# First attention of a four-block image kernel: head norms in 32 rows, position rows over two queues, head sums by additions, other work moved behind the scores

**Trace summary.** How to read it: one execution, slowest core, us unless ns; L and a number is a source line. 1 busy time by engine, 2 the same in 40 slices (tenths; PEclk the granted TensorE clock), 3 DMA queues, 4 the chain that set the end, 5 groups by cost and what they waited for, 6 DMA issues and landing times.

```text
span 194.8 us, 3119 instructions; the slowest of 8 cores (191.0 to 194.8 us)
## 1 busy us (share of the span) xinstructions
PE 160.4 (82%) x1198; PEld 99.5 (51%) x1198; DVE 139.9 (72%) x300; ACT 104.9 (54%) x223; POOL 35.3 (18%) x63
## 2 busy tenths in 40 slices
PE   7786629738599689369979999889999997999964
PEld 2473516413478468156623355334556554776842
DVE  2999999998937999942346599759999981320461
ACT  4756037206125939324245699679999974222350
POOL 4457055700001646500000000000000001400000
PEclk9999985975859969958999999987999999999987
DMA  5313980000000000000000000000000000000001
GB/s 132 91 31 67 205 274 18 0 0 3 0 3 3 0 2 0 0 0 0 3 0 2 0 3 0 0 0 3 2 0 3 0 0 0 5 0 0 0 0 54
DMA packets 2851, 4.41 MB, mean 23 GB/s; under 512 B 1426, under 2 KB 2132, under 8 KB 2836
## 3 DMA queue, kind: packets, MB, share of 16 engines
q1 hardware_dynamic: 2688, 4.11, 8.4%
q10 hardware_dynamic: 148, 0.10, 0.2%
HBM read 3.89 MB, written 0.32 MB: 22 GB/s over the span
## 4 chain that ended last, share of the span: by engine, by line
PE 58%; DVE 33%; ACT 4%; issue 3%; POOL 0%; PEldq 0%; DVEq 0%; POOLq 0%
PE PB L1074 16%; PE PB L1065 13%; DVE conv L715 10%; PE PB L1158 5%; DVE half_sum L676 4%; DVE rnorm L655 3%; DVE x L631 2%; PE PB L870 2%; DVE mag L641 2%; PE PB L912 2%; PE PB L1239 2%; PE PB L1025 2%; PE PB L1109 2%; PE PB L966 2%; PE PB L1209 1%
## 5 line engine op out<-in xcount | busy, mean ns | idle before, releaser
L777 DVE TENSOR_SCALAR prob<-t,adder_pack 128x512 f32<-128x512 f32 (+1 forms) x86 | 33.2, 464 | 4.2 <-ACT t L546 4.0
L1074 PE MATMUL PB<-products,adder_pack 128*32 128x512 f32 x104 | 30.6, 624 | 0.4 <-ACT products L534 0.4
L1074 PE MATMUL PB<-prob,adder_pack 128*32 128x512 f32 x152 | 30.8, 624 | 0.0
L534 ACT ACTIVATE products<-PB,n3a 128x512 f32<-128x512 f32 x52 | 30.2, 822 | 0.5 <-DVE t L816 0.5
L1065 PE MATMUL PB<-prob,adder_pack 128*32 128x512 f32 (+1 forms) x110 | 21.0, 561 | 0.0
L715 DVE SCALAR_TENSOR_TENSOR conv<-hid,ffn_pack,conv 128x256 f32<-128x256 f32 x32 | 20.0, 693 | 0.0
L1065 PE MATMUL PB<-products,adder_pack 128*32 128x512 f32 (+1 forms) x66 | 19.9, 556 | 0.0
L777 DVE TENSOR_SCALAR prob<-t2p,adder_pack 128x512 f32<-128x512 f32 x45 | 18.0, 482 | 2.1 <-PE PB L1065 2.0
L534 ACT ACTIVATE products<-t2p,n2a 128x512 f32<-128x512 f32 x27 | 17.0, 715 | 4.1 <-DVE t2p L807 2.4
L1074 PEld LDWEIGHTS PB<-prob,adder_pack 128*32 128x32 f32 x152 | 12.7, 112 | 7.7 <-DVE prob L777 3.0
L378 POOL COPY x4p<-x 128x256 f32<-128x256 f32 x2 | 0.8, 400 | 81.1 <-ACT x L572 81.1
(11 more groups left out here) (250 smaller groups left out, 294.7 us busy)
## 6 DMA issues: line engine op xcount, KB each, us to landing
late_pack<-in_late SPq DMA_DIRECT2D x1, 864.0 KB, 12.1
ffn_pack<-in_ffn SPq DMA_DIRECT2D x1, 594.0 KB, 6.5
ffw<-in_dw SPq DMA_DIRECT2D x1, 576.0 KB, 8.9
adder_pack<-in_adder SPq DMA_DIRECT2D x1, 407.5 KB, 9.9
attn_pack<-in_attn SPq DMA_DIRECT2D x1, 386.0 KB, 6.0
bias_rows<-in_mask SPq DMA_DIRECT2D x1, 320.0 KB, 6.5
x_raw<-in_x SPq DMA_DIRECT2D x2, 128.0 KB, 3.0
bias_rows<-postab SPq DMA_DIRECT2D x8, 32.0 KB
```

Of the source, the lines that this page charges most:

```text
L534: act.activation(slot[:, 0:PX] if len(src.shape) == 2 else slot, src, ACT.Abs, bias=bias, scale=0.5).then_inc(unit_act, 1)
L777: dve.tensor_scalar(slot[:, 0:PX] if len(src.shape) == 2 and src.shape[-1] == PX else slot, src, w, None, ALU.max).then_inc(unit_dve, 1)
L1074: ins = mm(PB[P1 * j:P1 * j + P1, 3], sel32[:, P1 - 1 - u % P1:2 * P1 - 1 - u % P1], slot, start=False, stop=False, tile_position=(0, P1 * ...
```

**Timings so far.**

- time, median of 3 runs: 196.91 us (196.79 to 197.51)
- the profiled execution's own time: 196.58 us
- its span (slowest core): 194.8 us
- busy in the span: PE / DVE / ACT / POOL: 160.4 / 139.9 / 104.9 / 35.3 us
- VectorE busy from 20 to 40 us of the span: 4.90, 4.97, 4.43 and 4.90 of each 5 us
- granted TensorE clock, 25 to 60 us, in steps of 5 us: 0.81 0.51 1.00 0.67 0.65 0.69 0.62
- sums of exponentials over heads (L676): 8 reductions, 7.7 us, mean 1032 ns

**Reference program.**

```python
x = x + dwconv(x, lpu_w); x_temp = x
x = windows(roll(x, (-4, -4)))                      # 8x8 windows, 64 pixels, 128 channels
q, k, v = heads(x @ qkv_w.T)                        # 16 heads of 8 channels
qn = q / maximum(norm(q), 1e-12); kn = k / maximum(norm(k), 1e-12)
attn = einsum('bhid,bhjd->bhij', qn, kn) * scale
tbl = hard_swish(table @ cpb_w1.T) @ cpb_w2.T
attn = attn + 16.0 * sigmoid(tbl[rpi]) + mask
attn = softmax(attn, axis=1)
o = unwindow(einsum('bhij,bhjd->bhid', attn, v) @ out_w.T)
x = rs1 * x_temp + ln(o, gamma1, beta1)
h = x @ pw1_w.T; h = h + dwconv(h, dw_w)
h = sr_scale * relu(h)**2 + sr_bias
x = rs2 * x + ln(h @ pw2_w.T, gamma2, beta2)        # then blocks 2 (adder), 3 and 4
```

**Modification.**

- Norms: a matmul with every fourth column of the head matrix puts the 32 norms of 32 channels' groups (each twice) into 32 rows, so that both images' square roots, reciprocals and limits are 128x256 in one go; a second set of small matmuls (`spread_norms`) spreads them to the 128 rows. q and k are copied from PSUM to SBUF first (`qk_raw`).
- Position rows: four transfers on SyncE's queue, four on ScalarE's; the feed-forward weights (`ffn`, `dw`) are issued before the table.
- Head sums: `row_sums` and `head_total` add halves, where `head_reciprocal` reduced a strided view.
- VectorE: `exponents`, `signs`, `batch_norms` and `halves` are moved behind the scores, the last to the end of the feed-forward part; the scaling of the first image's probabilities comes after the second image's maxima.
- GpSimd: zeroing `vbd` waits for the gate, zeroing of the six padded buffers for two exponentials; the feed-forward weights `pw2m`, `pw2c`, `wo_mean` go to ScalarE, the bias of `pw2` to TensorE.

```diff
@@ sync
+            sp.dma_start(tiles["ffn"][:, :], dram["ffn"]).then_inc(ffn_in, 16)
+            sp.dma_start(ffw[:].rearrange("p m t o -> p (m t o)"), dram["dw"].partition_broadcast(C)).then_inc(dw_in, 16)
             sp.wait_ge(tab_act, 1)
             sp.dma_start(postab..., tabs...).then_inc(tab_out, 16)
             sp.wait_ge(tab_out, 16)
-            for y in range(WS):
-                sp.dma_start(posraw[y * WS:y * WS + WS, :]..., postab[...]).then_inc(pos_in, 16)
-            sp.dma_start(tiles["ffn"][:, :], dram["ffn"]).then_inc(ffn_in, 16)
-            sp.dma_start(ffw[:]..., dram["dw"].partition_broadcast(C)).then_inc(dw_in, 16)
+            for y in range(0, WS, 2):
+                spread_table(sp, y).then_inc(pos_in, 16)
@@ gpsimd
+            pool.wait_ge(gate_dve, 1)
             pool.memset(vbd[:], 0.0).then_inc(zeroed, 1)
...
-            for t in (x2p, hid, a1x, t2p, x4p, py2):
-                pool.memset(t[:], 0.0).then_inc(zeroed, 1)
...
-            pool.wait_ge(pw2_act, HC + 1)
-            (pw2m, pw2c, wo_mean)
+            pool.wait_ge(exp_act, 2)
+            for t in (x2p, hid, a1x, t2p, x4p, py2):
+                pool.memset(t[:], 0.0).then_inc(zeroed, 1)
+            pool.wait_ge(prob_dve, 2 * B)
@@ scalar
+            act.wait_ge(tab_out, 16)
+            spread_table(act, 1).then_inc(pos_in, 16)
             act.wait_ge(lpu_pe, 1)
             act.copy(x1[:, 0, 0:PX], PB[:, 0, 0:PX]).then_inc(x1_act, 1)
             act.copy(x1[:, 0, PX:PX + SHIFT], PB[:, 0, 0:SHIFT]).then_inc(x1_act, 1)
-            for b in range(B):
-                act.wait_ge(qk_pe, b + 1)
-                act.activation(qk_sq[:, b]..., PB[:, 4 + b]..., ACT.Square).then_inc(sq_act, 1)
-            for b in range(B):
-                act.wait_ge(nrm_pe, b + 1)
-                act.activation(rnorm[:, b], PB[:, 1 + b], ACT.Sqrt).then_inc(nrm_act, 1)
+            for y in range(3, WS, 2):
+                spread_table(act, y).then_inc(pos_in, 16)
+            for b in range(B):
+                act.wait_ge(qk_dve, b + 1)
+                act.activation(qk_sq[:, b], qk_raw[:, b], ACT.Square).then_inc(sq_act, 1)
+            act.wait_ge(nrm_pe, B)
+            act.activation(rnorm[:]..., PB[:, 7, 0:B * C], ACT.Sqrt).then_inc(nrm_act, 1)
...
             exps(0)
+            (pw2m with its means, pw2c)
             exps(1)
@@ vector
-            (mag, exp2, up, raw2, batch norms)
-            normalise(0): reciprocal of rnorm[:, 0] 128x512, qn, kn, two qbd
-            normalise(1): the same of rnorm[:, 1]
+            dve.wait_ge(selt_pe, 1)
+            dve.tensor_scalar(selt[:, :], PB[:, 2, 0:C], 0.5, None, ALU.mult).then_inc(selt_dve, 1)
+            for b in range(B):
+                dve.wait_ge(qk_pe, b + 1)
+                dve.tensor_copy(qk_raw[:, b], PB[:, 4 + b]).then_inc(qk_dve, 1)
+            dve.wait_ge(nrm_act, 1)
+            own.link(dve.reciprocal(rnorm[:], rnorm[:]))
+            dve.tensor_scalar(rnorm[:], rnorm[:], 1.0 / NORM_MIN, None, ALU.min).then_inc(rnorm_dve, 1)
...
+            def row_sums(b):
+                for s in range(2):
+                    dve.wait_ge(exp_act, RG * b + 2 * s + 2)
+                    by = prob[:, b].rearrange("k r p h i -> k r (p h i)")
+                    own.mark(dve.tensor_tensor(head_sums[:, b, s], by[:, 2 * s], by[:, 2 * s + 1], ALU.add))
+            def head_total(b):
+                own.wait()
+                first = head_sums[:, b, 0]
+                by = first.rearrange("k (p h i) -> k p h i", p=2, h=HG)
+                own.link(dve.tensor_tensor(first, first, head_sums[:, b, 1], ALU.add))
+                own.link(dve.tensor_tensor(by[:, :, 0:2], by[:, :, 0:2], by[:, :, 2:4], ALU.add))
+                own.link(dve.tensor_tensor(rsum[:, b]..., by[:, :, 0], by[:, :, 1], ALU.add))
...
             maximum(0, 0)
             maximum(0, 1)
-            (halves of the adder weights)
+            exponents()
+            row_sums(0)
+            head_total(0)
+            maximum(1, 0)
+            maximum(1, 1)
             head_reciprocal(0)
-            probabilities(0, range(0, 1))
-            maximum(1, 0)
-            probabilities(0, range(1, 2))
-            maximum(1, 1)
-            (pw2_sum)
-            head_reciprocal(1)
-            reorder(0)
-            probabilities(1, range(0, 1))
-            probabilities(1, range(1, 2))
+            probabilities(0, range(2))
+            row_sums(1)
+            reorder(0)
+            head_total(1)
+            head_reciprocal(1)
+            probabilities(1, range(2))
             norm1(0)
+            signs()
             norm1_end(0)
             reorder(1)
+            batch_norms()
             depthwise(0, range(0, DEPTH_CUTS[0]))
@@ tensor
+            def head_norms(b):
+                pe.wait_ge(sq_act, b + 1)
+                for g in range(GR):
+                    ins = mm(PB[P1 * g:P1 * g + P1, 7, C * b:C * b + C], same_head[:, ::HD // 2], qk_sq[:, b, C * g:C * g + C], ..., tile_position=(0, P1 * g))
+                ins.then_inc(nrm_pe, 1)
+            def spread_norms():
+                pe.wait_ge(selt_dve, 1); pe.wait_ge(qk_dve, B); pe.wait_ge(vbd_act, 2 * B); pe.wait_ge(rnorm_dve, 1)
+                for b in range(B):
+                    for g in range(GR):
+                        ins = mm(PB[:, 4 + g, C * b:C * b + C], selt[P1 * g:P1 * g + P1, :], rnorm[P1 * g:P1 * g + P1, b], ..., tile_position=(P1 * g, 0))
+                ins.then_inc(rnorm_pe, 1)
...
-            for r in range(RG):
-                biases(0, r)
+            for r in range(0, BIASES_FIRST):
+                biases(0, r)
+            spread_norms()
+            for r in range(BIASES_FIRST, RG):
+                biases(0, r)
             score(0)
```

More of the change, by code:

```diff
@@ L47 @@
 PRODUCT_CUT = 2
-BIASES_FIRST = 2
+BIASES_FIRST = 3
 SIDE = 2 * WS - 1
@@ L207, in build @@
         low3, sum4, rec4 = sb("low3", [C, B, 2]), sb("sum4", [C, B, 2]), sb("rec4", [C, B, 2])
-        pix, pix_t = (t[:].rearrange("p b (h n) -> p b h n", h=2) for t in (qk_sq, rnorm))
+        pix, pix_t = (t[:].rearrange("p b (h n) -> p b h n", h=2) for t in (qk_sq, qk_raw))
         result = sb("result", [C, B, PX])
@@ L411, in _ @@
             act.copy(x1[:, 0, PX:PX + SHIFT], PB[:, 0, 0:SHIFT]).then_inc(x1_act, 1)
+            for y in range(3, WS, 2):
+                spread_table(act, y).then_inc(pos_in, 16)
             for b in range(B):
-                act.wait_ge(qk_pe, b + 1)
-                act.activation(qk_sq[:, b].rearrange("p (k n) -> p k n", k=2), PB[:, 4 + b].rearrange("p (k n) -> p k n", k=2), ACT.Square).then_inc(sq_act, 1)
-            for b in range(B):
-                act.wait_ge(nrm_pe, b + 1)
-                act.activation(rnorm[:, b], PB[:, 1 + b], ACT.Sqrt).then_inc(nrm_act, 1)
-            act.activation(junk, junk, ACT.Exp)
-            act.wait_ge(zeroed, 7)
-            act.wait_ge(maskl_pool, 1)
+                act.wait_ge(qk_dve, b + 1)
+                act.activation(qk_sq[:, b], qk_raw[:, b], ACT.Square).then_inc(sq_act, 1)
+            act.wait_ge(nrm_pe, B)
+            act.activation(rnorm[:].rearrange("p b n -> p (b n)"), PB[:, 7, 0:B * C], ACT.Sqrt).then_inc(nrm_act, 1)
             def half_masks(b):
                 act.wait_ge(qn_dve, b + 1)
-                for h in range(2):
+                for h in range(2 if b == 0 else HG):
                     act.activation(qbd[:, b, h], qn[:, b], ACT.Copy, scale=maskl[:, h:h + 1]).then_inc(qbd_act, 1)
             def values(b):
-                act.wait_ge(v_pe, b + 1)
                 for p in range(2):
@@ L446, in reorder @@
                 return eng(dst, bank(b, 1 + half)[:, 0:C].rearrange("c (p i t) -> c p i t", p=2, i=4))
+            act.wait_ge(zeroed, 7)
+            act.wait_ge(v_pe, B)
             values(0)
+            values(1)
+            act.activation(junk, junk, ACT.Exp)
+            act.wait_ge(maskl_pool, 1)
             half_masks(0)
-            values(1)
             half_masks(1)
@@ L455, in _ @@
             act.wait_ge(ffn_in, 16)
-            for m in range(HC):
-                act.activation(pw2m[:, m], pw2[:, m], ACT.Copy, scale=1.0 / C, accum_out=pw2_mean[:, m:m + 1]).then_inc(pw2_act, 1)
+            act.activation(wo_mean[:, :], wo, ACT.Copy, scale=1.0 / C).then_inc(wo_act, 1)
             act.activation(centre3, dwc[:, 3, CENTRE:CENTRE + 1], ACT.Identity, bias=one).then_inc(pw2_act, 1)
             exps(0)
+            for m in range(HC):
+                act.activation(pw2m[:, m], pw2[:, m], ACT.Copy, scale=-1.0 / C, accum_out=pw2_mean[:, m:m + 1]).then_inc(pw2_act, 1)
+            act.wait_ge(pw2_act, HC + 1)
+            for m in range(HC):
+                act.activation(pw2m[:, m], pw2[:, m], ACT.Identity, bias=pw2_mean[:, m:m + 1]).then_inc(pw2m_act, 1)
+            act.wait_ge(pw2m_act, HC)
+            act.activation(pw2c[:], pw2m[:], ACT.Copy, scale=col("srs")).then_inc(pw2c_act, 1)
             exps(1)
```

(84 more changed lines are left out.)

76 lines of the change are left out of this document (27 added, 49 removed).

**Predicted.** VectorE was taken as the limit until the first reorder at 51.36 us. Saving 5 to 6 us before the first maxima and about 7 to the reorder, less about 0.5 after, net 11 to 12, gave 185.5 us (182.0 to 190.0).

**After the run.** The kernel now needs 3.8% less time.

The changed kernel took 190.73 us (median of 5 runs) where the kernel before took 197.28 us. In some runs the cores of one die run slower than the other's whatever the kernel, and the ratio leaves these out, two of the five of the changed kernel: it is 0.9617 (95% interval 0.9568 to 0.9665), that is 7.6 us less than 197.28. The profiled execution took 189.14 us, with a span of 187.4 us on its slowest core.

A forecast was written before the change was run, and what follows sets the result against it.

The forecast's parts named there:

- the softmax term: From first maxima to first reorder: cheaper sums and no wait behind the second image save about 7 us more.
- an image's sums: In VectorE's softmax: summing over heads, 3.90 us an image before, was estimated at 2.4 us as additions.
- the way to the scores: Up to the first maxima: less VectorE work puts the norms' reciprocal near 18 us and the maxima 5 to 6 us earlier.
- about 2 us of queue: Ahead of the scores: the small part of the position table's delay behind the feed-forward weights that the sum included.
- behind the reorder: After the first reorder: about 0.5 us is lost, as the second image's probabilities are now ahead of the norm.
- The way to the other side: Table behind weights some 9 us late, ScalarE waiting, VectorE's additions held 5 us: ends near 199 us; slower 0.04.
- zeroing that holds VectorE's additions: In the softmax: GpSimd's moved zeroing holds VectorE's additions as it held the mag test, by 5 us.
- The halves of the adder weights: At the end of the feed-forward part: the moved halves hide behind the second pointwise product.
- The batch norms fill a gap: After the first reorder: the moved batch norms fill a gap; no separate size was given.

**Why the prediction was right or wrong.**

**The main cause.** The kernel became 7.6 us faster because VectorE's softmax stretch, from the first maxima to the first reorder, shrank from 21.6 to 14.2 us (means over eight cores; the maxima are VectorE's maximum over heads, the reorder its copy of the first image's attention output out of PSUM). Another 2.7 us were gained ahead of that stretch, and 3.4 us were given back behind it. Most of the shrinking is the order of the work: with VectorE's old order alone put back (the first image's scaling around the second's maxima, its reorder behind the second's sums and reciprocal), the kernel took 194.93 us, ratio 0.988 to the kernel before instead of 0.962, and that stretch grew to 18.9 us. The cheaper sums are the second part: with the strided reductions alone put back it took 192.0 us, ratio 0.975, and the stretch was 17.6 us. The two cannot simply be added: their 4.7 and 3.4 us are more than the 7.5 us measured.

**Right: direction, place, and the softmax term.** The forecast was 185.5 us, 182.0 to 190.0, against 197 before; the ratio makes 189.7 us of 197.28, inside by 0.3 us, and the median of all 5 runs, 190.73 us, lies just above the range. So the range held by little: the two misses told below both made the kernel slower than forecast. It said that the stretch from first maxima to reorder would save about 7 us; it saved 7.5 us. Its estimate of 2.4 us for an image's sums was a little low: the five additions take 0.69, 0.69, 0.69, 0.42 and 0.29 us, 2.8 us in sum. Its terms, 5 to 6, 7 and less 0.5 us, make 11.5 to 12.5, where it wrote 11 to 12.

**Wrong in size: the way to the scores.** The forecast had the reciprocal of the norms near 18 us and the first maxima 5 to 6 us earlier; the reciprocal came at 20.8 us (mean) and the maxima 2.7 us earlier. It counted VectorE's work, and that part was sound: with the position rows left out (and ScalarE's wait for the table with them), the reciprocal comes at 17.3 us, the maxima start at 23.1 us, 6.5 us earlier than before, and the kernel takes 185.81 us. What failed is the path of the position table: the forecast had "about 2 us of queue" for it, with no line of its own in the sum, and nothing for the landing of the eight rows, which the bias matmuls wait for. The table's write took 5.5 us instead of 1.9, as the feed-forward weights stood ahead of it on the queue; ScalarE waited for it ahead of the copy of x1, PE stood idle 4.2 us, its clock fell to 0.50, and the q and k matmuls took up to 3.8 us instead of 2.0. But that chain of waits is not by itself the price. With the weights put back behind the table, the write took 2.0 us and the norms came 3.6 us earlier, yet the maxima only 0.9 us; with x1 copied ahead of ScalarE's issues, the maxima came even 1.7 us later. Both times PE then waited for the position rows, with the weights behind the table on every core, by 1.1 to 3.0 us; in the changed kernel it waited for them on three cores. With the rows left out the norms came no earlier than with the weights behind the table (17.3 and 17.2 us), yet the maxima came 3.0 us earlier, of which about 0.6 us is GpSimd's work beside VectorE (an estimate: three cores were held by 0.7, 1.9 and 2.4 us, spread over eight). So the landing of the rows, and not the queue alone, was the term that was missing.

**Wrong in size: behind the reorder.** The forecast gave back about 0.5 us there; 3.4 us were given back. From the reorder to the first x2p, the sum that the feed-forward part starts from, it is 7.3 us instead of 5.3: VectorE now has the second image's total, reciprocal and scaling (0.68, 0.43, 0.29, 0.95 and 2.36 us, 4.7 us in sum) ahead of the norm of the first, where it had the scaling alone (2.35 us) and a wait of 1.2 us for ScalarE's root. That is read from the two traces, and no run took it apart. From x2p to the first convolution it is 3.5 us instead of 2.1: the second image's last attention matmuls stand ahead of the feed-forward part's first product on PE, and on five of the eight cores it runs at the lower clock (2.9 us instead of 1.6; 2.4 on average). With matmuls on zeros in PE's waits that product took 1.6 us and this piece 2.3 us. So 0.8 of the 1.4 us are PE's clock; the other 0.4 us won in that run went with a pause of 0.3 to 1.1 us inside the second image's attention matmuls, which stood elsewhere there and has no explanation.

**The way to the other side.** Named were the table behind the weights, some 9 us late, and zeroing that holds VectorE's additions for 5 us. The table was late by 3.6 us. The zeroing held none of the additions: one of 128x512 took 0.69 us beside GpSimd's zeroing and 0.68 us where none ran. The mag test, which took 3.88 us beside the zeroing before, takes 0.27 us in its new place.

**Terms that came out as said.** The halves of the adder weights, moved to the end of the feed-forward part, cost nothing: from the reciprocal of the first image's second norm to the first matmul of the adder sums the chain of waits takes 5.4 us in both kernels (84.09 to 89.53 us before, 77.53 to 82.98 us after, on each profile's slowest core), and the halves are not on it. The batch norms fill a gap: behind them VectorE still waits 0.8 us for ScalarE's first hidden copies.

**What to carry to other kernels.**

When work is taken off the engine that bounds a stretch, ask which transfer had been landing unseen beside it: here the position rows, which had landed about 1 us before the old reciprocals began, became the gate as soon as the norms were quicker. A run that leaves the transfer out tells at once what its path is worth (3.8 us at the first maxima here, with the wait for the table that hung on it); putting single waits right told little, as the next one took over. Where two halves of a job alternate on one engine, start the second half's round trip through the other engines before finishing the first; here the order, this and the first half's earlier reorder together, was worth 5.2 us of the kernel's time, cheaper sums 2.6 us.

**What the hardware showed that was not expected.**

Two queues hardly brought the rows faster. In the kernel before, eight transfers of 32 KB, issued over 5.7 us on one queue, let the bias matmuls start 7.7 us after the first issue (11.25 to 18.99 us); in the changed kernel, issued over 3.1 us on two queues, it was 6.9 to 7.4 us on the three cores where PE waited for them. The Trainium skill, DMA: Bandwidth & Descriptors, section "Issuing engines are not separate DMA queues", says that starting transfers on several engines saves only the time to start them; the traces show no more than that: 2.6 us of issuing were saved, and 0.3 to 0.8 us of the time to landing.

From the timeline of the changed kernel's slowest core, an addition beside the zeroing, and the mag test (a comparison of weights with a constant) in its new place:

```profile
32.19 0.69 DVE L723 TENSOR_TENSOR products<-prob 128x512 f32<-128x512 f32 x1
32.22 0.64 POOL L367 MEMSET x2p<- 128x648 f32 x1 [12.49 <-ACT prob L442]
...
47.92 0.27 DVE L686 TENSOR_SCALAR mag<-attn_pack 128x256 f32<-128x256 f32 x1
```

GpSimd's zeroing went with a VectorE instruction of one SBUF input and a constant that took 3.88 us instead of 0.27, but not with a longer addition of two SBUF operands (0.69 us, and 0.68 us where none ran), while beside GpSimd's scaling of the feed-forward weights VectorE's qbd products (of q with a constant, for the scores) took 1.30 to 3.05 us for two instead of 0.61, with the weights put back behind the table. The Trainium skill, SBUF — State Buffer, section "Who interferes with whom", says that a VectorE instruction with two SBUF inputs contends with a GpSimd instruction that reads SBUF and not with one that only writes it, and that the 2-port performance modes, which `tensor_scalar` can enter, contend with GpSimd. The traces agree with the second half of the first rule and with slow `tensor_scalar`s beside GpSimd; which mode these ran in, no run here shows.

PE's standing still for 0.3 to 1.6 us inside a row of equal matmuls, which the profile puts down to "issue", stayed without an explanation: it moved from the second image's attention to the first when matmuls were added ahead of it.
